# Gram parts issued in pairs, with two features' embedding matmuls behind each pair, in a recommendation-tower kernel

## The chip, the core and the metric

The kernel runs on one core of a Trainium2 chip. The metric is device time in microseconds (us), the median of three runs. The engines are named as in the profile: PE is TensorE (PEld its weight loads), ACT is ScalarE, DVE is VectorE, POOL is GpSimd, SP is SyncE.

## The reference

A batch of 512 rows looks up one 128-wide embedding in each of 27 tables. The top network's first layer takes the 27 embeddings, the 351 dot products between different embeddings of a row, and 16 dense values.

```
e = stack([tbl_f[ids[:, f]] for f in range(27)], axis=1)       # (512, 27, 128)
interactions = einsum('bfd,bgd->bfg', e, e)[:, triu_i, triu_j] # (512, 351)
h = concatenate([e.reshape(512, -1), interactions, dense_ctx], axis=1)
h = maximum(h @ W_top1 + b_top1, 0)     # (512, 3823) @ (3823, 512)
h = maximum(h @ W_top2 + b_top2, 0)     # (512, 512) @ (512, 256)
y = h @ W_top3                          # (512, 1)
```

## The kernel before, in words

The batch is four tiles of 128 rows, tile 0 to tile 3 (`t`, and `u` for the tile whose sums are being finished). Each engine runs a list of instructions in the order in which the code writes them, and engines meet through semaphores. Nothing but that order and those waits decides when work starts.

For each tile, POOL gathers the 27 embeddings (`rows`, a ring of 14), PE transposes them four features at a time (a quad, `transposes(t, q)`, L534), and ACT and DVE split each value into a high and a low part (`e`, L289 and L414). The 27 embeddings enter layer 1 by `embeddings_h1(t, first, end)`: per feature three matmuls of 128x512 (L555, L556, L557) that add into the tile's `h1_ps` bank.

The dot products are made by `gram(t, part)`, L584: eight parts to a tile, each four matmuls of 128x224 into one half of `gram_ps`. Even parts use one half (two banks) and odd parts the other. A part must be emptied before the part two later may write: ACT copies half of the product to `y` (`half_a`, L305), DVE adds the other half to it (`add_b`, L425) and raises `y_sum_ready`. So PE's part waits for the sum of the part two before:

```
if part >= 2:
    pe.wait_ge(y_sum_ready, GP * t + part - 1)
```

ACT's queue is written out by hand. In tiles 0 to 2 it is `half_a` of parts 0 to 4, four copies that move finished products to their place (`move_x(u, 0, 0)`, L315, which need the sum of part 3), `half_a` of part 5, four more copies (`move_x(u, 0, 1)`), and `half_a` of parts 6 and 7. DVE's list is alike, with its own copies (L433) at the same two places. In tile 3 ACT has only the first four copies there, DVE has both groups, and POOL (L267) takes the others.

Behind the gram parts of tiles 1 and 2, PE runs the second layer of the tile before (`layer2(u - 1)`, L625, 16 matmuls). It writes a bank of `gram_ps`, so it waits for the sum of part 6. In tile 3 nothing of that kind follows: there `embeddings_h1(u, 20, 27)` comes next, then `pairs_h1(u)` (L597 to L599), which needs all products moved and split by `split_x` (ACT L327, DVE L440), then the last layers of tile 3. `gram`'s order in tiles 1 and 2 is in `grams(t)`; that of tile 3 is written out at the end of the tensor block.

Of the kernel before, what the change touches and what calls it, by code (L numbers as in the profile page):

```python
# [5 lines left out]
def dlrm_tower(nc, dense_ctx, ids, tables, W_top1, b_top1, W_top2, b_top2, W_top3, y_out):  # L6
# [43 lines left out]
    with ctx:  # L50
# [105 lines left out]
        def features(part, f0, f1):  # L156
            return e[:, part, :, f0:f1].rearrange("p b f -> p f b")
# [366 lines left out]
        def _(pe):  # L524
# [17 lines left out]
            def transposes(t, q):  # L542
                for f in quad_features(q):
                    transpose(t, f)

            def embeddings_h1(t, first, end):
                for f in range(first, end):
                    if f == 0 and t >= 2:
                        pe.wait_ge(h1_ready, 2 * (t - 1))
                    if f % QF == 0:  # L550
                        pe.wait_ge(e_lo_ready, t * NQ + f // QF + 1)
                    if t == 0:
                        pe.wait_ge(w_lo_ready, f + 1)
                    out, hi, lo = h1_ps[t % 2][:, :], features(0, f, f + 1)[:, 0, :], features(1, f, f + 1)[:, 0, :]
                    nc.tensor.matmul(out, hi, w_hi[:, f, :], start=f == 0, stop=False)  # L555
                    nc.tensor.matmul(out, hi, w_lo[:, f, :], start=False, stop=False)  # L556
                    last = nc.tensor.matmul(out, lo, w_hi[:, f, :], start=False, stop=False)  # L557
                    if f % QF == QF - 1 or f == F - 1:
                        last.then_inc(e_used, 1)

            def gram(t, part):
                if part == 0:
                    pe.wait_ge(e_lo_ready, (t + 1) * NQ)
                    if t == 0:
                        pe.wait_ge(pads_ready, 3)
                        pe.wait_ge(w_lo_ready, F)
                    if t >= 1:
                        pe.wait_ge(h1T_dve_ready, t)
                        pe.wait_ge(h1T_act_ready, t)
                if part == 0 and t >= 2:  # L570
                    pe.wait_ge(h2_act_ready, t - 1)
                    pe.wait_ge(h2_dve_ready, t - 1)
                if part == 1 and t >= 2:
                    pe.wait_ge(y_ready, t - 1)
                if part == 1 and t == NT - 1:
                    pe.wait_ge(h2_act_ready, t)
                    pe.wait_ge(h2_dve_ready, t)
                if part >= 2:
                    pe.wait_ge(y_sum_ready, GP * t + part - 1)
                for g in range(PG):  # L580
                    b = SPG * (part * PG + g)
                    at = (part % 2 * PG + g) * GSTEP
                    pair = e[:, :, b:b + SPG, :]
                    last = nc.tensor.matmul(gram_ps[:, at:at + 2 * GM],  # L584
                                            pair[:, 0, :, :].rearrange("p s f -> p (s f)"),
                                            pair[:, :, :, 0:FM], start=True, stop=True)
                last.then_inc(gram_done, 1)
# [41 lines left out]
            def layer3(t):  # L629
                if t + 2 < NT:  # L630
                    pe.wait_ge(y_sum_ready, GP * (t + 2))
                pe.wait_ge(h2_act_ready, t + 1)
                nc.tensor.matmul(y_ps(t), w3[:, 0:1], h2T[:, 0, :], start=True, stop=False)
                pe.wait_ge(h2_dve_ready, t + 1)
                nc.tensor.matmul(y_ps(t), w3[:, 1:2], h2T[:, 1, :], start=False, stop=True).then_inc(y_done, 1)

            def grams(t):
                gram(t, 0)
                gram(t, 1)
                embeddings_h1(t, 20, 21)  # L640
                gram(t, 2)
                embeddings_h1(t, 21, 22)
                gram(t, 3)
                embeddings_h1(t, 22, 23)
                gram(t, 4)
                embeddings_h1(t, 23, 24)
                transposes(t + 1, 0)
                gram(t, 5)
                embeddings_h1(t, 24, 25)
                gram(t, 6)  # L650
                embeddings_h1(t, 25, 26)
                gram(t, 7)
                embeddings_h1(t, 26, 27)

# [4 lines left out]
            for u in range(NT - 1):  # L659
                t = u + 1  # L660
                if u == 0:
                    gram(u, 0)
                    gram(u, 1)
                    embeddings_h1(u, 21, 22)
                    gram(u, 2)
                    gram(u, 3)
                    embeddings_h1(u, 22, 23)
                    gram(u, 4)
                    transposes(t, 0)
                    gram(u, 5)  # L670
                    embeddings_h1(u, 23, 24)
                    gram(u, 6)
                    gram(u, 7)
                    transposes(t, 1)
                    embeddings_h1(u, 24, 27)
                else:
                    grams(u)
                    transposes(t, 1)
                    layer2(u - 1)
# [25 lines left out]
            u = NT - 1  # L705
# [4 lines left out]
            gram(u, 0)  # L710
            gram(u, 1)
            layer3(u - 1)
            embeddings_h1(u, 14, 15)
            gram(u, 2)
            embeddings_h1(u, 15, 16)
            gram(u, 3)
            embeddings_h1(u, 16, 17)
            gram(u, 4)
            embeddings_h1(u, 17, 18)
            gram(u, 5)  # L720
            embeddings_h1(u, 18, 19)
            gram(u, 6)
            embeddings_h1(u, 19, 20)
            gram(u, 7)
            embeddings_h1(u, 20, 27)
            pairs_h1(u)
# [27 lines left out]
```

## Time and profile before

| what | before |
|---|---|
| median of 3 runs | 180.66 us (180.57 to 180.68) |
| profiled execution, device time | 180.62 us |
| its span, first to last instruction | 178.8 us |
| PE busy | 152.1 us (85%) |
| PE weight loads busy | 133.7 us (75%) |
| DVE, ACT, POOL busy | 114.7, 103.6, 106.7 us |
| mean granted TensorE clock | 0.981 |

The span leaves out 1.8 us that lie before the first and behind the last instruction. PE is the busiest engine, but busy time is an average over the whole kernel: at the start PE waits for gathered rows, and at single places it waits for ACT and DVE. The rows below show some of these places.

### The profile page before, as it was taken

To read this page: it belongs to the slowest core of one execution; us is meant where nothing else is said; L and a number is where in the kernel's file an instruction comes from. 1 tells how busy PE (TensorE), PEld (TensorE's weight loads), DVE (VectorE), ACT (ScalarE), POOL (GpSimd) and SP (SyncE) were. 2 spreads that over 40 slices of the span, in tenths; PEclk is the share of its full clock that TensorE was granted. 3 is DMA by queue.
4 is the path that set the end of the run, shared out by engine and by line. 5 is a ranking of instruction groups with operands and counts; after the bars stand their busy time and mean duration, and the time that the engine had idled before them with its cause. 6 is when DMAs were issued, how large, how long until landed. Compare 5 with 4: busy or idle time off the path is not lost.

```text
span 178.8 us, 2281 instructions
## 1 busy us (share of the span) xinstructions
PE 152.1 (85%) x744; PEld 133.7 (75%) x744; DVE 114.7 (64%) x204; ACT 103.6 (58%) x197; POOL 106.7 (60%) x122
## 2 busy tenths in 40 slices
PE   0037978873987879998999999999999999999885
PEld 0014857652976878987999898999898989899754
DVE  6777999996478970944587574055866753569401
ACT  2575979882379941943498562245984625375220
POOL 4777777777777777777567777775677500033000
PEclk9999999998599999999999999999999999999999
DMA  5988888853333822122212121212122200000000
GB/s 121 289 255 298 254 240 273 268 144 94 82 103 90 181 83 77 46 62 50 53 29 61 46 51 51 58 45 62 29 62 51 55 1 0 0 0 0 4 0 0
DMA packets 10021, 16.40 MB, mean 92 GB/s; under 512 B 3876, under 2 KB 4392, under 8 KB 9956
## 3 DMA queue, kind: packets, MB, share of 16 engines
q1 hardware_dynamic: 6553, 9.17, 17.1%
q0 software_dynamic: 3456, 7.08, 15.1%
q8 instruction: 6, 0.10, 0.3%
q14 instruction: 6, 0.05, 0.1%
HBM read 16.24 MB, written 0.00 MB: 91 GB/s over the span
## 4 chain that ended last, share of the span: by engine, by line
PE 56%; POOL 12%; DMA 10%; ACT 9%; issue 8%; DVE 6%; ACTq 0%
POOL rows L259 12%; PE h_ps L555 10%; DMA rows<-in_tbl,ids_sb 9%; PE h_ps L556 8%; PE h_ps L557 8%; PE gram_ps L584 7%; ACT stage_a L315 5%; PE gram_ps L625 5%; PE tp_ps L534 5%; PE h_ps L597 4%; PE h_ps L599 4%; PE h_ps L598 4%; ACT y L305 2%; DVE stage_a L433 2%; DVE y L425 2%
## 5 line engine op out<-in xcount | busy, mean ns | idle before, releaser
L259 POOL DMA_INDIRECT rows<-in_tbl,ids_sb x108 | 102.8, 952 | 37.4 <-issue 30.2
L555 PE MATMUL h_ps<-w_hi,e 128*128 128x512 f32 x108 | 53.3, 494 | 0.0
L556 PE MATMUL h_ps<-w_lo,e 128*128 128x512 f32 x108 | 44.0, 408 | 0.0
L557 PE MATMUL h_ps<-w_hi,e 128*128 128x512 f32 x108 | 43.5, 403 | 0.0
L414 DVE TENSOR_TENSOR e<-tp_ps,e 128x512 fp32r<-128x512 f32 (+1 forms) x28 | 31.8, 1150 | 17.9 <-ACT x L295 9.5
L534 PE MATMUL tp_ps<-ident,rows 128*128 128x128 f32 x108 | 22.0, 295 | 19.5 <-DMA rows<-in_tbl,ids_sb 18.6
L289 ACT ACTIVATE e<-tp_ps 128x512 fp32r<-128x512 f32 (+1 forms) x28 | 28.9, 1064 | 16.1 <-PE tp_ps L534 10.9
L534 PEld LDWEIGHTS tp_ps<-ident,rows 128*128 128x128 f32 x108 | 13.8, 144 | 27.1 <-DMA rows<-in_tbl,ids_sb 14.8
L555 PEld LDWEIGHTS h_ps<-w_hi,e 128*128 128x128 f32 x108 | 33.1, 306 | 1.1 <-issue 0.4
L556 PEld LDWEIGHTS h_ps<-w_lo,e 128*128 128x128 f32 x108 | 33.8, 313 | 0.0
L557 PEld LDWEIGHTS h_ps<-w_hi,e 128*128 128x128 f32 x108 | 33.0, 306 | 0.5
L425 DVE TENSOR_TENSOR y<-y,gram_ps 128x448 f32<-128x448 f32 x32 | 19.3, 620 | 16.4 <-ACT y L305 16.4
L305 ACT ACTIVATE y<-gram_ps 128x448 f32<-128x448 f32 x32 | 16.8, 545 | 18.6 <-PE gram_ps L584 18.6
L584 PE MATMUL gram_ps<-e 128*128 128x224 f32 x128 | 21.4, 299 | 3.6 <-DVE x L417 1.6
L584 PEld LDWEIGHTS gram_ps<-e 128*128 128x128 f32 x128 | 19.4, 208 | 6.3 <-DVE y L425 2.5
L315 ACT ACTIVATE stage_a<-y 27x112 f32<-27x112 f32 (+1 forms) x56 | 22.6, 403 | 1.7 <-DVE y L425 1.0
L433 DVE COPY stage_a<-y 27x112 f32<-27x112 f32 x64 | 18.8, 293 | 1.1
L407 DVE TENSOR_TENSOR w_lo<-gram_ps,w_hi 128x512 fp32r<-128x512 f32 x27 | 18.0, 685 | 1.5 <-ACT gram_ps L278 1.0
L267 POOL COPY stage_a<-y 27x112 f32<-27x112 f32 (+1 forms) x8 | 3.2, 399 | 20.4 <-DVE y L425 20.2
L274 ACT ACTIVATE w_hi<-stage_a 128x512 fp32r<-128x512 f32 x20 | 12.2, 623 | 4.5 <-DMA stage_a<-in_W_top 4.5
L597 PE MATMUL h_ps<-wp,x 128*128 128x512 f32 x28 | 11.3, 402 | 0.5 <-DVE x L440 0.5
L598 PE MATMUL h_ps<-wp,x 128*128 128x512 f32 x28 | 11.0, 391 | 0.0
(48 smaller groups left out, 111.0 us busy)
## 6 DMA issues: line engine op xcount, KB each, us to landing
stage_a<-in_W_top SPq DMA_DIRECT2D x10, 512.0 KB, 4.7
rows<-in_tbl,ids_sb POOLq DMA_INDIRECT x108, 3.6
y<-in_W_top SPq DMA_DIRECT2D x3, 512.0 KB, 4.6
w<-in_W_top SPq DMA_DIRECT2D x1, 512.0 KB, 4.6
w_pairs<-in_W_top SPq DMA_DIRECT2D x11, 28.0 KB
w_pairs<-in_W_top SPq DMA_DIRECT2D x11, 24.0 KB
y<-in_W_top SPq DMA_DIRECT2D x1, 256.0 KB, 3.3
w_pairs<-in_W_top SPq DMA_DIRECT2D x5, 12.0 KB
```

The lines of the kernel that those rows point to most:

```text
L259: nc.gpsimd.indirect_dma_start(rows[:, n % RING, :], None, tables[f], bass.IndirectOffsetOnAxis(ids_sb[:, t, f:f + 1], 0)).then_inc(rows_l ...
L289: last = nc.scalar.activation(features(0, fs[0], fs[-1] + 1), tp_ps[k % 2][:, 0:len(fs), :], ACT.Copy)
L305: nc.scalar.activation(y_groups[:, part * PG:(part + 1) * PG, :], gram_view(part, 0), ACT.Copy, scale=0.5).then_inc(half_a_ready, 1)
L315: last = nc.scalar.activation(dst, src, ACT.Copy)
L414: last = nc.vector.tensor_tensor(features(1, fs[0], fs[-1] + 1), tp_ps[k % 2][:, 0:len(fs), :], features(0, fs[0], fs[-1] + 1), ALU.subtract)
L425: nc.vector.tensor_tensor(sums, sums, gram_view(part, 1), ALU.add).then_inc(y_sum_ready, 1)
L433: last = nc.vector.tensor_copy(dst, src)
L534: last = nc.tensor.transpose(tp_ps[k % 2][:, i, :], rows[:, n % RING, :], ident[:, :])
L555: nc.tensor.matmul(out, hi, w_hi[:, f, :], start=f == 0, stop=False)
L556: nc.tensor.matmul(out, hi, w_lo[:, f, :], start=False, stop=False)
L557: last = nc.tensor.matmul(out, lo, w_hi[:, f, :], start=False, stop=False)
L584: last = nc.tensor.matmul(gram_ps[:, at:at + 2 * GM], pair[:, 0, :, :].rearrange("p s f -> p (s f)"), pair[:, :, :, 0:FM], start=True, sto ...
```

## The change

`grams(t)` (tiles 1 and 2) and the written-out order of tile 3 are put differently. Parts 0 and 1 already stood together. Now parts 2 and 3, and 6 and 7, stand together too (in tile 3 parts 4 and 5 as well), and the embedding matmuls that stood between them one feature at a time are issued two features at a time behind each two parts. In tiles 1 and 2 the transposes of the next tile still stand between parts 4 and 5. The number of instructions, their operands and every wait are the same. Tile 0 is not touched.

```diff
             def grams(t):
                 gram(t, 0)
                 gram(t, 1)
-                embeddings_h1(t, 20, 21)
+                embeddings_h1(t, 20, 22)
                 gram(t, 2)
-                embeddings_h1(t, 21, 22)
                 gram(t, 3)
-                embeddings_h1(t, 22, 23)
+                embeddings_h1(t, 22, 24)
                 gram(t, 4)
-                embeddings_h1(t, 23, 24)
                 transposes(t + 1, 0)
                 gram(t, 5)
-                embeddings_h1(t, 24, 25)
+                embeddings_h1(t, 24, 26)
                 gram(t, 6)
-                embeddings_h1(t, 25, 26)
                 gram(t, 7)
                 embeddings_h1(t, 26, 27)
...
             layer3(u - 1)
-            embeddings_h1(u, 14, 15)
+            embeddings_h1(u, 14, 16)
             gram(u, 2)
-            embeddings_h1(u, 15, 16)
             gram(u, 3)
-            embeddings_h1(u, 16, 17)
+            embeddings_h1(u, 16, 18)
             gram(u, 4)
-            embeddings_h1(u, 17, 18)
             gram(u, 5)
-            embeddings_h1(u, 18, 19)
+            embeddings_h1(u, 18, 20)
             gram(u, 6)
-            embeddings_h1(u, 19, 20)
             gram(u, 7)
             embeddings_h1(u, 20, 27)
```

This is PE's order in tile 1 before, from part 2 (first row) to part 4 (last row). Three rows L555 to L557 are one feature, and `x4` is the four matmuls of one part. Feature 20 stands ahead of the first row.

```order
L584 MATMUL gram_ps<-e 128x224 x4
L555 MATMUL h_ps<-w_hi,e 128x512
L556 MATMUL h_ps<-w_lo,e 128x512
L557 MATMUL h_ps<-w_hi,e 128x512
L584 MATMUL gram_ps<-e 128x224 x4
L555 MATMUL h_ps<-w_hi,e 128x512
L556 MATMUL h_ps<-w_lo,e 128x512
L557 MATMUL h_ps<-w_hi,e 128x512
L584 MATMUL gram_ps<-e 128x224 x4
```

This is PE's order in tile 1 now, at the same place: behind feature 20 comes feature 21, then parts 2 and 3 (`x8`), features 22 and 23, and part 4.

```order
L555 MATMUL h_ps<-w_hi,e 128x512
L556 MATMUL h_ps<-w_lo,e 128x512
L557 MATMUL h_ps<-w_hi,e 128x512
L584 MATMUL gram_ps<-e 128x224 x8
L555 MATMUL h_ps<-w_hi,e 128x512
L556 MATMUL h_ps<-w_lo,e 128x512
L557 MATMUL h_ps<-w_hi,e 128x512
L555 MATMUL h_ps<-w_hi,e 128x512
L556 MATMUL h_ps<-w_lo,e 128x512
L557 MATMUL h_ps<-w_hi,e 128x512
L584 MATMUL gram_ps<-e 128x224 x4
```

Feature 23 has moved from behind part 4 to ahead of it, so four features stand ahead of part 4 where three stood. Tile 3 changes in the same way, with features 14 to 17.

ACT's queue in tile 1 is the same before and now. These are its rows from `half_a` of parts 1 to 4 (first row) to those of parts 6 and 7 (last row), with what they wait for; the rows of L315 are the moves.

```order
L305 ACTIVATE y<-gram_ps 128x448 [waits gram_done] x4
L315 ACTIVATE stage_a<-y 27x7x16 [waits x_lo_ready,y_sum_ready]
L315 ACTIVATE stage_a<-y 27x7x16 x2
L315 ACTIVATE stage_a<-y 27x6x16
L305 ACTIVATE y<-gram_ps 128x448 [waits gram_done]
L315 ACTIVATE stage_a<-y 27x7x16 [waits x_lo_ready,y_sum_ready]
L315 ACTIVATE stage_a<-y 27x7x16 x2
L315 ACTIVATE stage_a<-y 27x6x16
L305 ACTIVATE y<-gram_ps 128x448 [waits gram_done] x2
```

Nothing has moved on ACT: its eight moves still stand behind `half_a` of part 4, and `half_a` of parts 5 to 7 behind them.

## Rows read from the trace of the kernel before

**Rows 1.** Busy time by stretch: us, PE, PEld, DVE, ACT, POOL busy, PE clock, DMA

```profile
94.10:118.70 24.60, 24.56 (x125) 22.91 (x126) 13.28 (x23) 12.42 (x23) 18.81 (x20) 1.00 0.21 54
129.60:151.90 22.30, 22.30 (x122) 20.39 (x123) 13.47 (x23) 12.71 (x24) 9.37 (x10) 1.00 0.14 34
```

**Rows 2.** The chain that ended last, in tile 1: start us, us, what

```profile
88.92 0.39 ACT stage_a L315
...
90.56 0.55 ACT y L305
...
92.79 0.56 ACT y L305
93.37 0.63 DVE y L425
94.14 2.02 PE gram_ps L625 x16
```

**Rows 3.** Timeline of PE in tile 1: start us, us, engine, line, operation

```profile
84.20 0.52 PE L555 MATMUL h_ps<-w_hi,e 128*128 128x512 f32 x1
...
85.21 0.71 PE L584 MATMUL gram_ps<-e 128*128 128x224 f32 x4
...
86.58 0.60 PE L584 MATMUL gram_ps<-e 128*128 128x224 f32 x4
...
87.02 0.52 PE L555 MATMUL h_ps<-w_hi,e 128*128 128x512 f32 x1
...
87.84 0.60 PE L584 MATMUL gram_ps<-e 128*128 128x224 f32 x4
```

**Rows 4.** Timeline of PE, two features one behind the other (features of tile 2)

```profile
97.06 0.40 PE L557 MATMUL h_ps<-w_hi,e 128*128 128x512 f32 x1
...
97.76 0.40 PE L557 MATMUL h_ps<-w_hi,e 128*128 128x512 f32 x1
```

**Rows 5.** Timeline of PE in tile 2: parts 0 and 1, feature 20, part 4

```profile
118.76 1.05 PE L584 MATMUL gram_ps<-e 128*128 128x224 f32 x8
...
119.65 0.52 PE L555 MATMUL h_ps<-w_hi,e 128*128 128x512 f32 x1
...
123.27 0.60 PE L584 MATMUL gram_ps<-e 128*128 128x224 f32 x4
```

**Rows 6.** Timeline of ACT and DVE in tile 1, parts 0 and 1

```profile
83.95 1.00 ACT L305 ACTIVATE y<-gram_ps 128x448 f32<-128x448 f32 x2 [0.86 <-PE gram_ps L584]
...
84.53 1.15 DVE L425 TENSOR_TENSOR y<-y,gram_ps 128x448 f32<-128x448 f32 x2 [1.61 <-ACT y L305]
```

**Rows 7.** Timeline of tile 3, all engines; brackets: idle before, and releaser

```profile
153.86 0.61 PE L555 MATMUL h_ps<-w_hi,e 128*128 128x512 f32 x1
...
154.78 0.60 PE L584 MATMUL gram_ps<-e 128*128 128x224 f32 x4
...
157.29 0.60 PE L584 MATMUL gram_ps<-e 128*128 128x224 f32 x4
...
157.93 0.55 ACT L305 ACTIVATE y<-gram_ps 128x448 f32<-128x448 f32 x1 [0.71 <-PE gram_ps L584]
...
160.03 0.98 ACT L305 ACTIVATE y<-gram_ps 128x448 f32<-128x448 f32 x2
...
161.26 1.10 DVE L433 COPY stage_a<-y 27x112 f32<-27x112 f32 x4
...
161.29 0.71 PE L584 MATMUL gram_ps<-e 128*128 128x224 f32 x4
...
167.65 0.50 PE L597 MATMUL h_ps<-wp,x 128*128 128x512 f32 x1 [0.55 <-DVE x L440]
```

**Rows 8.** Busy time by stretch, tile 0, columns as in rows 1

```profile
42.40:44.40 2.00, 0.35 (x3) 0.03 (x2) 1.19 (x2) 0.70 (x2) 1.38 (x3) 0.65 0.31 86
44.40:49.70 5.30, 5.30 (x21) 4.92 (x22) 2.55 (x4) 1.86 (x4) 4.07 (x5) 0.50 0.28 77
...
53.50:55.00 1.50, 0.79 (x7) 0.79 (x8) 1.41 (x4) 1.44 (x5) 1.20 (x2) 1.00 0.40 112
```

## The prediction, made before the changed kernel ran

> **What bounds the kernel now.** I began with the busy time by stretch. Between the gram stages PE is never free: 24.56 of 24.60 us between the stages of tiles 1 and 2, and 22.30 of 22.30 us between those of tiles 2 and 3 [rows 1]. So what is late at the end of a gram stage is late at the start of the next, microsecond for microsecond. What decides is which engine ends a gram stage.
>
> The chain of waits says that in tile 1 it is not PE. The chain runs through ACT: the four moves from 88.92, `half_a` of part 5 at 90.56, four moves again, `half_a` of part 6 at 92.79, then DVE's sum at 93.37, and PE's `layer2` at 94.14 [rows 2]. ACT has no gap there, since one piece begins where the other ends. PE, with its parts and features, is ahead of that chain and waits for it before `layer2`.
>
> The next question is what starts that run of ACT. It is `half_a` of part 4, the last piece ahead of the moves in ACT's queue. The moves themselves need only the sum of part 3, but ACT takes its list in order. In tile 3 part 4 begins on PE at 157.29, and `half_a` of part 4 at 157.93, for which ACT had stood idle 0.71 us [rows 7]: 0.64 us from the part's start to its copy. In tile 1 part 4 starts at 87.84 [rows 3], so `layer2` at 94.14 comes 6.30 us behind it. The time of **part 4 on PE** therefore sets the end of the stage, and whatever PE does behind part 4 in the stage is covered.
>
> **The change, part by part.** Nothing is added or taken away: only positions change. The prices come from PE's timeline.
>
> A feature behind a feature costs 0.70 us (97.06 to 97.76) [rows 4]. A part costs 0.44 (86.58 to 87.02), and the feature behind it 0.82 (87.02 to 87.84) [rows 3]. So a switch from gram matmuls to embedding matmuls costs 0.82 - 0.70 = 0.12 us, and each that is saved gives 0.12. Two parts in a row cost 0.89 (118.76 to 119.65) [rows 5].
>
> For this price there is a rule too. The Trainium skill (TensorE: Matmul & The Clock Gate, sections "LDWEIGHTS (loading the stationary operand)" and "Back-to-back issue gap", with step 1 of "Step-by-step") says that weights of the next tile load while the current matmul runs, and gives 128/1.2 = 107 ns for the load and 224/2.4 + 2.5 = 96 ns for a matmul as wide as a gram one. As an estimate from that page a switch would leave only some 10 ns uncovered, a saved switch would be worth almost nothing, and the sum below would be about 0.3 us higher, near 182.1. The row's 0.12 is a measured duration of this kernel, and I take it.
>
> *Tile 1.* Feature 20 starts at 84.20 before and after. Before: part 2 at 85.21 (it waited, since 84.20 + 0.82 = 85.02), part 3 at 86.58, part 4 at 87.84 [rows 3]. After: 84.20 + 0.82 + 0.70 = 85.72 for part 2, then 0.88 for two parts, then 0.82 + 0.70, which is 88.12 for part 4. The shift is **+0.28 us**. In it are one more feature ahead of part 4 (+0.70), a wait that goes with its restart (0.19 + 0.11), and one switch less (0.12).
>
> Does a pair of parts wait for its sums? In tile 1 the copies of parts 0 and 1 start at 83.95, the two adds at 84.53, and both have ended at 85.68 [rows 6]. Part 2 at 85.72 finds its sum ready, and so does part 3 at 86.16. For part 4, I add 0.64 to the copy, 0.58 from copy to add (92.79 to 93.37) and 0.63 for the add [rows 2, 7]: 85.72 + 1.85 = 87.57, ahead of 88.12. Part 5 needs the second sum of the pair, some 0.53 later (1.15 for two adds [rows 6] less 0.62 for one), at 88.10, and comes behind part 4 and the transposes. No wait there either.
>
> ACT then starts `half_a` of part 4 0.28 us later and everything behind it in its queue too: `layer2` at 88.12 + 6.30 = 94.42 instead of 94.14. PE must not be later than that. Its part 7 needs the sum of part 5: copy at 90.56 + 0.28 = 90.84, sum at 92.05. PE is at part 7 near 91.4 (88.12, three parts and the transposes at 0.44 each, which I take to be as long as a part, and 1.52 for two features), so it waits about 0.65 us, a wait that did not exist before. Then come part 7 with its restart (0.55: from part 2, which had waited too, to part 3 it took 86.58 - 85.21 = 1.37, less 0.82 for the feature [rows 3]), feature 26 (0.82), and a quad of transposes (0.44). That is 93.9, still ahead of 94.42. PE's saved switches behind part 4 and this new wait lie in the shade of ACT. They cost nothing while ACT is the later one; without that cover the wait would cost its 0.65.
>
> *Tile 2.* Feature 20 at 119.65, part 4 at 123.27 before [rows 5]. After: 119.65 + 1.52 + 0.88 + 1.52 = 123.57. Shift **+0.30 us**, and `layer2` follows as in tile 1.
>
> *Tile 3.* Feature 14 starts at 153.86 and part 2 at 154.78, later than the sum of part 0, so there is no wait to be won [rows 7]. After: 154.78 + 0.70 = 155.48, + 0.88 + 1.52 = 157.88 for part 4, which was at 157.29. Shift **+0.59 us**. Behind it stands the same run: ACT's copy of part 4 (157.93), four moves, its copy of part 5 (160.03), DVE's sum of it, DVE's moves from 161.26, the last two sums, eight moves, the splits, and `pairs_h1` at 167.65 [rows 7]. At its end PE waited 0.55 us for DVE's split [rows 7], so it is that run and not PE that sets 167.65. Part 7 waits for the sum of part 5 now, until 161.29 + 0.59 = 161.88, and seven features stand behind it as before: PE reaches `pairs_h1` 0.59 later too, and the wait of 0.55 stays. `pairs_h1` starts at 168.24, and all that follows is one chain to the end.
>
> **The sum** against the profiled execution: 180.62 + 0.28 + 0.30 + 0.59 = 181.79 us. The median shown is 180.66, so 0.04 higher, which gives 181.8 us, or 0.65% slower. Anything within 0.2%, which is 0.36 us, is about what a measurement of this kernel can't tell from no change.
>
> **The rivals.**
> *PE's own time counts (faster).* If the stages of tiles 1 and 2 were ended by PE, the change would win in each the wait (0.30) and three switches (0.36), and in tile 3 three switches: 2 x 0.66 + 0.36 = 1.68, hence 179.0 us. Its place is `layer2`'s wait, and it decides once part 4 to `layer2` takes less than 6.30 - 0.28 = 6.02 us. For it speaks that PE is busy 85% of the span; against it that ACT has no gap between 88.92 and 92.79 [rows 2], and that its pieces are the same. Chance 0.06.
> *The delays are absorbed (no change).* The shifts of tiles 1 and 2 would vanish in waits behind them, and most of tile 3's. PE's stretches between the stages hold 0.04 us of idle time in all [rows 1], so there is little to absorb them. 180.6 us. Chance 0.08.
> *Only tile 3 counts.* Something I do not see brings ACT back in tiles 1 and 2, and only +0.59 is left: 181.25 us. Chance 0.09.
> *The clock falls (much slower).* In tile 3 PE is idle before part 7: part 6 ends near 160.7 (157.88 + 3 x 0.44 + 1.52), and the sum comes at 161.88, about 1.15 us. In tile 0 the granted clock fell to 0.50 (1.2 GHz) for 5.3 us behind a stretch in which PE was busy 0.35 of 2.00 us, but it was 1.00 around a wait of PE with 0.79 of 1.50 us busy [rows 8]. PE's work of 5.3 us at half clock would be 2.65 us less, of which 0.55 is slack: +2.1 on top, 183.9 us. The new wait is nearer to the second case, since PE is full on both sides of it. Chance 0.05.
> My forecast has 0.72.
>
> **How the numbers follow.** The forecast's own range is 181.3 to 182.3: the lower end if the moves and copies of ACT lose a few hundredths between pieces that they had, the upper end if a saved switch is worth nothing (three of them ahead of the parts 4, so +0.36, the bound from below of that price) and a pair waits some 0.15 us for a sum. The range of 8 in 10 takes in the tile 3 case and reaches from 181.0 to 182.4. Outside are the faster, the unchanged and the clock case, 0.19 together. Faster is 0.06, same 0.08, slower 0.72 + 0.09 + 0.05 = 0.86.
>
> **What the new profile would show.** Right: in tile 1 PE starts part 4 3.92 us behind feature 20 instead of 3.64 (84.20 to 88.12), no wait of PE before parts 2 to 5; a wait of some 0.65 us before part 7 in tiles 1 and 2 and of 1.15 us in tile 3; `layer2` about 6.30 us behind part 4 in tiles 1 and 2; `pairs_h1` in tile 3 10.36 us behind part 4; ACT's groups unchanged in busy time, with more idle time before the copies of `gram_ps`. Wrong: part 4 less than 0.1 us later, or `layer2` less than 6.1 us behind it, or the granted clock below 1.00 behind part 7 of tile 3. What would upset the sum most is a pair whose second part waits for its sum, since that delays part 4 too, or a run on ACT that is shorter because it was never full.

## The result and the profile after

| | before | after |
|---|---|---|
| median of 10 runs each | 180.73 us | 182.31 us |
| lowest and highest | 180.52, 181.51 us | 181.79, 183.30 us |
| ratio to before | | 1.0084, 95% interval 1.0061 to 1.0108 |
| profiled execution, device time | 180.62 us | 182.05 us |
| its span | 178.8 us | 180.2 us |

The change made the kernel slower, by 0.6 to 1.1%. The forecast was 181.8 us with a range of 181.0 to 182.4. The two profiled executions are 1.43 us apart.

The page of the changed kernel begins so. PE, PEld and ACT have done the same work as before, to within 0.3 us, in a longer span:

```profile
span 180.2 us, 2281 instructions
## 1 busy us (share of the span) xinstructions
PE 152.2 (84%) x744; PEld 133.6 (74%) x744; DVE 114.3 (63%) x204; ACT 103.3 (57%) x197; POOL 106.3 (59%) x122
```

This is the chain that ended last, in tile 1 of the changed kernel (start us, us, what), against [rows 2]:

```profile
89.42 0.40 ACT stage_a L315
...
91.11 0.54 ACT y L305
...
93.31 0.55 ACT y L305
93.89 0.63 DVE y L425
94.65 2.02 PE gram_ps L625 x16
```

The same pieces follow each other at the same distances, to within 0.05 us: from the first move to `layer2` 5.23 us now and 5.22 before. Only the start of the run is later.

The timeline of tile 1 shows why (start us, us, engine, line, operation; brackets: idle before, releaser), against [rows 3, 6]:

```profile
84.38 0.52 PE L555 MATMUL h_ps<-w_hi,e 128*128 128x512 f32 x1
...
85.92 1.05 PE L584 MATMUL gram_ps<-e 128*128 128x224 f32 x8
...
87.14 1.15 DVE L425 TENSOR_TENSOR y<-y,gram_ps 128x448 f32<-128x448 f32 x2 [1.28 <-ACT y L305]
...
88.34 0.60 PE L584 MATMUL gram_ps<-e 128*128 128x224 f32 x4
...
88.98 0.55 ACT L305 ACTIVATE y<-gram_ps 128x448 f32<-128x448 f32 x1 [1.43 <-PE gram_ps L584]
...
91.21 0.60 PE L584 MATMUL gram_ps<-e 128*128 128x224 f32 x4
...
92.36 0.71 PE L584 MATMUL gram_ps<-e 128*128 128x224 f32 x4 [0.55 <-DVE y L425]
...
93.89 1.15 DVE L425 TENSOR_TENSOR y<-y,gram_ps 128x448 f32<-128x448 f32 x2 [0.41 <-ACT y L305]
```

PE has no wait at the pair of parts 2 and 3 (`x8`, 0.71 us behind feature 21, with no bracket), and part 4 starts 3.96 us behind feature 20, where it was 3.64. ACT stands idle 1.43 us before its copy of part 4. The row at 92.36 is the new wait before part 7. In the last row DVE had stood idle 0.41 us for ACT's copy of part 6, so of the two queues ACT's is the later one here. `layer2` begins 6.31 us behind part 4; it was 6.30.

In tile 2, against [rows 5]:

```profile
119.27 1.05 PE L584 MATMUL gram_ps<-e 128*128 128x224 f32 x8
...
124.11 0.60 PE L584 MATMUL gram_ps<-e 128*128 128x224 f32 x4
...
128.13 0.71 PE L584 MATMUL gram_ps<-e 128*128 128x224 f32 x4 [0.55 <-DVE y L425]
...
130.42 0.80 PE L625 MATMUL gram_ps<-stage_a,w 128*128 128x128 f32 x5 [0.33 <-DVE y L425]
```

Part 4 stands 4.84 us behind part 0 (4.51 before), and `layer2` 6.31 us behind part 4. In tile 3, against [rows 7]:

```profile
154.71 0.61 PE L555 MATMUL h_ps<-w_hi,e 128*128 128x512 f32 x1
...
158.74 1.05 PE L584 MATMUL gram_ps<-e 128*128 128x224 f32 x8
...
162.74 0.71 PE L584 MATMUL gram_ps<-e 128*128 128x224 f32 x4 [0.98 <-DVE y L425]
...
169.10 0.50 PE L597 MATMUL h_ps<-wp,x 128*128 128x512 f32 x1 [0.54 <-DVE x L440]
```

Part 4 comes 4.03 us behind feature 14 (3.43 before), and `pairs_h1` 10.36 us behind part 4, as before. Between the stages PE is as full as in [rows 1], and the clock stayed at 1.00 around the wait of tile 3 (columns as there):

```profile
94.65:119.20 24.55, 24.55 (x125) 22.87 (x126) 13.49 (x23) 12.36 (x23) 18.46 (x21) 1.00 0.21 52
...
130.40:152.80 22.40, 22.38 (x124) 20.48 (x124) 13.48 (x23) 12.77 (x24) 8.52 (x10) 1.00 0.12 31
161.00:164.00 3.00, 2.02 (x13) 1.79 (x13) 2.54 (x9) 1.96 (x5) 0.00 (x0) 1.00 0.00 0
```

### The profile page after: what moved, and what is told of

Same layout as the page of the kernel before. It is cut to its first block, busy times and chain, and to the rows that moved or that the text cites. A ratio compares the mean times of both kernels' runs of the same rounds, so it can differ in the third digit from the quotient of the medians.

```text
span 180.2 us, 2281 instructions
## 1 busy us (share of the span) xinstructions
PE 152.2 (84%) x744; PEld 133.6 (74%) x744; DVE 114.3 (63%) x204; ACT 103.3 (57%) x197; POOL 106.3 (59%) x122
## 4 chain that ended last, share of the span: by engine, by line
PE 59%; POOL 10%; ACT 9%; DMA 8%; issue 7%; DVE 6%; ACTq 0%
PE h_ps L555 11%; POOL rows L259 10%; PE h_ps L556 10%; PE h_ps L557 9%; DMA rows<-in_tbl,ids_sb 7%; PE gram_ps L584 6%; ACT stage_a L315 5%; PE tp_ps L534 5%; PE gram_ps L625 5%; PE h_ps L597 4%; PE h_ps L599 4%; PE h_ps L598 4%; ACT y L305 2%; DVE stage_a L433 2%; DVE y L425 2%
## 5 line engine op out<-in xcount | busy, mean ns | idle before, releaser
L555 PE MATMUL h_ps<-w_hi,e 128*128 128x512 f32 x108 | 52.5, 486 | 0.0
L557 PE MATMUL h_ps<-w_hi,e 128*128 128x512 f32 x108 | 44.1, 409 | 0.0
L555 PEld LDWEIGHTS h_ps<-w_hi,e 128*128 128x128 f32 x108 | 33.1, 307 | 1.0 <-issue 0.4
L557 PEld LDWEIGHTS h_ps<-w_hi,e 128*128 128x128 f32 x108 | 33.1, 306 | 0.6
L584 PE MATMUL gram_ps<-e 128*128 128x224 f32 x128 | 20.5, 296 | 5.1 <-DVE y L425 3.3
L584 PEld LDWEIGHTS gram_ps<-e 128*128 128x128 f32 x128 | 18.4, 204 | 7.9 <-DVE y L425 4.4
L315 ACT ACTIVATE stage_a<-y 27x112 f32<-27x112 f32 (+1 forms) x56 | 22.6, 404 | 1.7 <-DVE y L425 1.0
```

The source lines that it names most:

```text
L315: last = nc.scalar.activation(dst, src, ACT.Copy)
L584: last = nc.tensor.matmul(gram_ps[:, at:at + 2 * GM], pair[:, 0, :, :].rearrange("p s f -> p (s f)"), pair[:, :, :, 0:FM], start=True, sto ...
```

## The experiments

The start of the kernel scatters, as is shown below. So beside the medians this table gives, from each run's profiled execution, the stretch from PE's first gram matmul of tile 1 to the start of the last instructions of `layer3` in tile 3 (before: 83.24 to 176.63). It holds all that any of these kernels changes.

| kernel | median us | ratio, 95% interval | stretch us | against before |
|---|---|---|---|---|
| before | 180.72 to 180.77 | | 93.39 | |
| the change | 182.31 | 1.0084 (1.0061 to 1.0108) | 94.64 | +1.25 |
| the change, again | 182.07 | 1.0080 (1.0054 to 1.0106) | 94.64 | +1.25 |
| first half only | 181.99 | 1.0065 (1.0041 to 1.0090) | 94.72 | +1.33 |
| second half only | 180.90 | 1.0006 (0.9986 to 1.0025) | 93.40 | +0.01 |
| tile 3 only | 181.55 | 1.0047 (1.0022 to 1.0072) | 94.00 | +0.61 |
| the change, moves first | 179.91 | 0.9948 (0.9920 to 0.9976) | 92.73 | -0.66 |
| before, moves first | 181.68 | 1.0074 (1.0037 to 1.0110) | 94.26 | +0.87 |
| part 4 early | 179.67 | 0.9944 (0.9921 to 0.9968) | 92.22 | -1.17 |
| part 4 early, moves first | 179.12 | 0.9918 (0.9886 to 0.9950) | 91.84 | -1.55 |

### The change up to part 4 alone

```diff
 # against the changed kernel, tiles 1 and 2; tile 3 alike, with 18, 19, 20
                 gram(t, 5)
-                embeddings_h1(t, 24, 26)
+                embeddings_h1(t, 24, 25)
                 gram(t, 6)
+                embeddings_h1(t, 25, 26)
                 gram(t, 7)
```

> Only the first half of the change: parts 2 and 3 in a pair with two features ahead of them and two behind, so that part 4 comes as late as in the changed kernel; parts 5, 6 and 7 keep one feature behind each, as before. Theory (the position of part 4 sets the start of ACT's run of moves, and that run sets the end of the stage; what PE does behind part 4 is covered): all of the loss, about +1.2 us, so near 182.0 us, with part 4 to layer 2 at 6.3 us. Rival (the loss is the new wait of PE before part 7, which comes from the pair of parts 6 and 7): no loss, near 180.7 us or a little less, since the wait is gone.

All of the loss is there: +1.33 us in the stretch, 0.08 more than with the whole change. In tile 1 part 4 starts 4.92 us behind part 0 as in the changed kernel (83.29 to 88.21), and `layer2` 6.30 us behind part 4:

```profile
88.21 0.60 PE L584 MATMUL gram_ps<-e 128*128 128x224 f32 x4
...
92.21 0.71 PE L584 MATMUL gram_ps<-e 128*128 128x224 f32 x4 [0.43 <-DVE y L425]
...
94.51 1.69 PE L625 MATMUL gram_ps<-stage_a,w 128*128 128x128 f32 x13 [0.33 <-DVE y L425]
```

PE waits before part 7 although parts 6 and 7 are not a pair. In tiles 1 and 2 the wait follows from the late part 4, not from the pair.

### The change behind part 4 alone

```diff
 # against before, tiles 1 and 2
                 gram(t, 5)
-                embeddings_h1(t, 24, 25)
+                embeddings_h1(t, 24, 26)
                 gram(t, 6)
-                embeddings_h1(t, 25, 26)
                 gram(t, 7)
 # tile 3
             gram(u, 4)
-            embeddings_h1(u, 17, 18)
             gram(u, 5)
-            embeddings_h1(u, 18, 19)
+            embeddings_h1(u, 17, 19)
             gram(u, 6)
-            embeddings_h1(u, 19, 20)
             gram(u, 7)
-            embeddings_h1(u, 20, 27)
+            embeddings_h1(u, 19, 27)
```

> Only the second half of the change: up to part 4 everything as before, then two features behind part 5 (tiles 1 and 2) or between parts 5 and 6 (tile 3), and parts 6 and 7 in a pair. Theory: no change, 180.7 us within 0.3 us, since part 4 is where it was and ACT's run hides what PE does behind it. Rival (wait before part 7, from the pair 6 and 7): the loss of the changed kernel, 181.8 to 182.3 us.

No change: +0.01 us in the stretch. In tile 1 part 4 is 4.60 us behind part 0 (84.08), and `layer2` 6.29 us behind part 4, with parts 6 and 7 in a pair that waits for nothing:

```profile
88.68 0.60 PE L584 MATMUL gram_ps<-e 128*128 128x224 f32 x4
...
92.36 1.05 PE L584 MATMUL gram_ps<-e 128*128 128x224 f32 x8
...
94.97 0.80 PE L625 MATMUL gram_ps<-stage_a,w 128*128 128x128 f32 x5 [0.29 <-DVE y L425]
```

The two runs together put the whole loss ahead of part 4. The switch that is saved behind it is worth nothing, because ACT is the later one there: PE still waits 0.29 us for the sum before `layer2`. In tile 3 of this run PE does wait before part 7, 0.69 us in the profile, and the stretch is the same, so that wait costs nothing either.

### Tile 3 alone

Tiles 1 and 2 are as before, and tile 3 is as in the changed kernel.

> Only tile 3 is changed, tiles 1 and 2 as before. Theory: the shift of part 4 in tile 3 alone, +0.59 us, near 181.3 us. Rival (the slip of tiles 1 and 2 is absorbed on the way and all of the loss is in tile 3): +1.2 us or more, 182.0 us.

The stretch is 0.61 us longer, and the median's interval (+0.4 to +1.3 us) holds 0.59. Tile 3 is about half of the loss, and so tiles 1 and 2 are the other half.

### The change again, and the scatter of the start

> The changed kernel once more. Its median was 0.3 to 0.4 us more above before than the three shifts of part 4 add up to, and its profiled execution began tile 1's gram stage 0.18 us later. If that is scatter of the start (gathers and weight loads), this run has its median between 181.8 and 182.1 us and the start of tile 1's gram stage anywhere within 0.3 us of 83.24; if the change itself does something ahead of tile 1's gram stage or in between the stages, the median is 182.3 us again and the start is late again.

The median is 182.07 us, at the upper end of what scatter would allow, and the stretch is 94.64 us again, to the hundredth. The start of tile 1's gram stage was late again, within the 0.3 us. These are the starts of part 0 of tile 1 in this run and in that with only tile 3 changed:

```profile
83.52 0.68 PE L584 MATMUL gram_ps<-e 128*128 128x224 f32 x4 [0.56 <-ACT stage_a L342]
```

```profile
84.48 0.68 PE L584 MATMUL gram_ps<-e 128*128 128x224 f32 x4 [0.57 <-ACT stage_a L342]
```

In the second every engine's order up to there is that of before, and it began 1.24 us later than before's. Over the ten profiled executions this point lies between 83.16 and 84.48 us. So the start alone scatters by more than what the profiled pair shows beyond 1.25 us (0.18 of its 1.43), and more of it can be in the medians. Both executions of the changed kernel reached this point later than before's (83.42 and 83.52 against 83.24), and whether the change adds something small there stays open; no engine's order ahead of that point was changed.

### Moves ahead of the sum of part 4, on the changed kernel

```diff
 # ACT, tiles 1 and 2; DVE alike with its own moves; tile 3 alike on both
-                sums(u, 0, 5)
+                sums(u, 0, 4)
                 move_x(u, 0, 0)
-                sums(u, 5, 6)
+                sums(u, 4, 6)
                 move_x(u, 0, 1)
```

> The changed kernel, but in tiles 1 to 3 ACT's and DVE's first group of moves stands ahead of the sum of part 4 and no longer behind it. The moves need only the sum of part 3. Theory: the run of ACT then starts at the sum of part 3 (88.3 us in tile 1 of the changed kernel's trace) and not 0.64 us behind the start of part 4 (89.0), and the copies of parts 4 and 5 follow each other without moves between them. Worked out from the rows of the changed kernel: layer 2 of tile 1 comes 0.75 us earlier, tile 2 the same, the last sum of tile 3 0.6 us earlier, together 2.1 us less than the changed kernel, near 180.2 us, and some 0.5 to 0.8 us less than before. Rival (part 4's position on PE matters by itself, not through ACT's queue): as the changed kernel, 182.3 us.

0.66 us less than before in the stretch, and 1.91 less than the changed kernel (2.1 expected). In tile 1 ACT's moves now start at the sum of part 3, and part 4 (88.13) is no longer what starts its run:

```profile
88.10 1.65 ACT L315 ACTIVATE stage_a<-y 27x112 f32<-27x112 f32 x4 [0.76 <-DVE y L430]
...
89.76 0.98 ACT L305 ACTIVATE y<-gram_ps 128x448 f32<-128x448 f32 x2
...
92.42 0.98 ACT L305 ACTIVATE y<-gram_ps 128x448 f32<-128x448 f32 x2
...
93.77 0.46 PE L635 MATMUL gram_ps<-stage_a,w 128*128 128x128 f32 x2 [0.26 <-DVE y L430]
```

(L635 is `layer2` in this kernel.) `layer2` starts 5.64 us behind part 4 and not 6.31. PE's order was not touched, so the late part 4 had cost time only through the queues of ACT and DVE. This run reorders both, and no run reorders one alone; that ACT's was the later one in tile 1 is read from DVE's idle 0.41 us in the changed kernel's rows.

### The same order of moves on the kernel before

The same edit of ACT's and DVE's queues, with PE's order as before.

> The kernel before, with the same new order of moves and sums on ACT and DVE as in the run with the paired order. Worked out from the rows of before: part 6 must wait for the sum of part 4, which is copied behind the moves now (91.35 instead of 90.80 us in tile 1), part 7 comes one feature later, and PE reaches layer 2 near 94.4 us instead of 94.14; in tile 3 the last sum comes 0.5 us later. Together +0.8 to +1.1 us, near 181.7 us: with one feature between parts the new queue order loses, with pairs it wins. Rival (the moves ahead of part 4's copy are better in any case): 180.0 us or less.

+0.87 us, inside what was expected. Part 6 waits for the sum of part 4, part 7 comes a feature later, and PE reaches `layer2` without a wait, as the later one:

```profile
91.27 0.71 PE L594 MATMUL gram_ps<-e 128*128 128x224 f32 x4 [0.38 <-DVE y L430]
...
92.64 0.60 PE L594 MATMUL gram_ps<-e 128*128 128x224 f32 x4
...
94.34 0.39 PE L635 MATMUL gram_ps<-stage_a,w 128*128 128x128 f32 x2
```

So what PE's order is worth depends on the queues behind it, and the other way round. The pairs of the change lose with the old queues and win with the new ones, and the new queues lose without the pairs.

### Part 4 early

In the orders written out below, `g4` is gram part 4, `e15` the matmuls of feature 15, and L is `layer3`.

```diff
 # against before, tiles 1 and 2
                 embeddings_h1(t, 20, 21)
                 gram(t, 2)
-                embeddings_h1(t, 21, 22)
                 gram(t, 3)
-                embeddings_h1(t, 22, 23)
+                embeddings_h1(t, 21, 22)
                 gram(t, 4)
-                embeddings_h1(t, 23, 24)
                 transposes(t + 1, 0)
                 gram(t, 5)
-                embeddings_h1(t, 24, 25)
+                embeddings_h1(t, 22, 24)
                 gram(t, 6)
-                embeddings_h1(t, 25, 26)
+                embeddings_h1(t, 24, 26)
                 gram(t, 7)
 # tile 3: L e14 g2 g3 e15 g4 g5 e16 e17 g6 e18 g7 e19 to e26
```

> Parts 2 and 3 in a pair, but only two features ahead of part 4 (one before the pair, one behind it) where before had three and the change four; the features left over stand behind part 5 and part 6 (two each in tiles 1 and 2; two and one in tile 3). The queues of ACT and DVE are those of before. Theory (the earlier part 4, the earlier the stage ends, until PE itself is the later one): part 4 can start as soon as the sum of part 2 is there, 1.9 us behind part 2, at 87.1 instead of 87.84 us in tile 1 and at 156.7 instead of 157.29 us in tile 3. ACT's run would bring layer 2 to 93.5, PE's own work to 93.7, so 0.45 us are won in tiles 1 and 2 each and 0.55 in tile 3: 1.4 us in all, near 179.3 us. Rival (with this kernel any pairing costs, by stalls for the sums): 181 us or more.

Faster than before by 0.3 to 0.8%, with 1.17 us less in the stretch where 1.4 was expected. So pairs can win with the old queues too, if part 4 comes early. Tile 3 gives 0.53: `pairs_h1` is 15.18 us behind part 0 of tile 3 (151.32 to 166.50), and it was 15.71. Tiles 1 and 2 give 0.27 and 0.25 and not 0.45 (a further 0.11 lies between the stages: from `layer2` to the next part 0 it takes 24.57 and 22.31 us, and took 24.62 and 22.37):

```profile
87.22 0.71 PE L584 MATMUL gram_ps<-e 128*128 128x224 f32 x4
...
90.19 0.61 PE L584 MATMUL gram_ps<-e 128*128 128x224 f32 x4
...
92.17 0.60 PE L584 MATMUL gram_ps<-e 128*128 128x224 f32 x4
...
93.44 0.60 PE L534 MATMUL tp_ps<-ident,rows 128*128 128x128 f32 x4
93.88 0.83 PE L625 MATMUL gram_ps<-stage_a,w 128*128 128x128 f32 x6
```

Part 4 is near where it was expected (87.22, and 87.1 was forecast). Behind it no row has a bracket and each starts where the one before lets it, so PE runs without a wait from part 4 to `layer2` and is the later one. I had put PE's arrival at 93.7, 0.2 us too early.

### Part 4 early, and the moves first

This puts both together: PE's order is g0 g1 e20 g2 g3 e21 g4, transposes, g5 e22 e23 e24 g6 g7 e25 e26 (tile 3: L e14 g2 g3 e15 g4 g5 e16 e17 e18 g6 g7 e19 to e26), with the queues of ACT and DVE as in the two runs with the moves first.

> As the run with two features ahead of part 4, and besides it the moves ahead of part 4's sum on ACT and DVE, with three features between parts 5 and 6 and parts 6 and 7 in a pair, so that part 6 comes when the sum of part 4 is there. Theory: ACT's run is shorter by 0.15 us more and PE has one switch less, so layer 2 comes near 93.55 us in tile 1 and the last sum of tile 3 0.65 us earlier than before: 1.7 to 1.9 us in all, near 178.9 us. From there PE is the bound of the stages, so that nothing more is to be had from the order of ACT. Rival (the two gains are the same one and do not add): no better than the run without the moves first, 179.3 us.

The fastest of these kernels: 179.12 us, 0.5 to 1.1% below before, and 1.55 us less in the stretch. That is short of the 1.7 to 1.9 us expected. It beats the run without the moves first by 0.38 us in the stretch: `layer2` comes 10.51 and 10.41 us behind part 0 in tiles 1 and 2 (10.63 and 10.56 there), and `pairs_h1` 15.07 us behind it in tile 3 (15.18).

These 0.38 us do not show that the two gains add. PE's order differs too, by one more pair and so one switch less, and 0.12 and 0.15 us in tiles 1 and 2 are about the 0.12 of one switch, where PE was the later one already. What the new queues give by themselves here was not run alone. On the changed kernel they had given 1.91 us, so the two gains overlap for the most part.

These are the waits of PE from 80 us to the end (who waited for whom, us, times, longest):

```profile
PE gram_ps L594 <- ACT stage_a L342: 0.6, 1, 0.6
PE gram_ps L618 <- ACT y L338: 0.5, 1, 0.5
PE gram_ps L635 <- DVE stage_a L456: 0.2, 1, 0.2
```

None of them is for a sum of gram parts. But the same view for the weight loads (PEld) has six such waits, two in each tile:

```profile
PEld gram_ps L594 <- DVE y L430: 1.8, 6, 0.3
```

They stand ahead of parts 2 and 4 (in tile 3 ahead of parts 4 and 6). Part 2 of tile 1 had such a wait in the kernel before too, and has no bracket in [rows 3] either. So a short wait of PE for a sum is found in the rows of its weight loads, and this kernel still has six.

## Why the prediction was right

*What ends a gram stage* was read rightly: ACT's run, started by the copy of part 4. It was then shown from both sides. Only what delays part 4 costs (the two half changes), and taking the moves out from behind that copy turns the loss into a gain with PE's order unchanged.

*The shifts of part 4* were forecast as 0.28, 0.30 and 0.59 us, and measured as 0.32, 0.33 and 0.60. They add up to 1.25 where the forecast had 1.17, and 1.25 is what the measured stretch grew by. The small rest is in the prices: from feature 20 to part 4 of tile 1 the five steps took 0.83, 0.71, 0.89, 0.83 and 0.70, and the forecast had 0.82, 0.70, 0.88, 0.82 and 0.70.

*The saved switch.* In the pairs of the changed kernel the first matmul of a feature behind a gram part again takes 0.36 us to the next (86.81 to 87.17), and 0.24 in the feature behind it (87.64 to 87.88). That is the 0.12 of the forecast. The estimate of 10 ns had come from the weight load's figure in the Trainium skill (TensorE: Matmul & The Clock Gate, section "LDWEIGHTS (loading the stationary operand)"), and the trace does not agree with it. The sum by that estimate, near 182.1, is nearer to both medians, but it would have the three shifts 0.3 us larger than 1.17, near 1.5, and they came to 1.25.

*The pairs do not wait for their sums:* right. The adds of parts 2 and 3 end at 88.29, and part 5 needs the second of them at 89.14.

*The new wait before part 7* was put at 0.65 us in tiles 1 and 2 and at 1.15 in tile 3. From the end of part 6 at 0.44 us it is 92.36 - 91.65 = 0.71 and 162.74 - 161.60 = 1.14. It cost nothing in itself, and it did not lower the clock, as the clock rival would have had it (1.00 from 161.00 to 164.00).

*The distances behind part 4*, 6.30 us to `layer2` and 10.36 us to `pairs_h1`, came out as 6.31, 6.31 and 10.36.

*What was off.* The medians are 1.58 and 1.35 us above before's, and the forecast was 1.17: 0.08 is from the shifts, and the rest, 0.33 and 0.10, I put down to the scatter of the start, which the forecast did not allow for. That the start scatters by over a microsecond is shown; that it explains the rest of the medians is argued from it. The intervals of both medians (+1.1 to +2.0 us and +1.0 to +1.9 us) hold 1.17 and 1.25, so they can't settle it. The first median, 182.31 us, lies just above the 181.3 to 182.3 that the forecast gave itself without its rivals, and the reasons given there for the upper end (a switch worth nothing, a pair that waits) did not come about. The rivals are out: PE's own time did not count (nothing gained behind part 4), nothing was absorbed (24.55 of 24.55 us of PE busy), and tiles 1 and 2 lost as much as tile 3.

## What to carry to other kernels

Where an engine works through a hand-written queue, look for the first instruction of its last uninterrupted run and for what that instruction waits on: here one gram part. Behind that point work may be grouped as long as that queue stays the later one. What is put ahead of it costs its length, less the waits and switches that it does away with: a feature of 0.70 us cost 0.32 us where it also filled a wait, and 0.60 where it did not. Before grouping, move out of that queue's way what is ready earlier, and count how much of the saving the engine that then becomes the later one leaves.

## What the runs showed that was not expected

The first gram matmul of tile 1 lay between 83.16 and 84.48 us in ten profiled executions of kernels that are the same up to there. The spread of the medians' runs (180.5 to 181.5 us for before) has the same size, so effects under half a microsecond are better read from a stretch of the profile than from the median of ten runs: two profiled executions of the changed kernel gave 94.64 us for that stretch both times.
